# Four bias rows brought in as one 8 KB load and spread inside SBUF

### What does this kernel compute?

```python
x = x + attn(layernorm(x), ctx_1024, in_proj_weight, in_proj_bias, out_w, out_b)   # 16 heads of 32, model width 512
h = layernorm(x) @ weight @ aux_weight1 @ aux_weight2
x = x + tanh(h + bias)
# inside attn: kp = k @ w_k.T + b_k;  vp = v @ w_v.T + b_v;  out = ctx @ out_w.T + out_b
```

### Which lines change?

The four bias rows lie side by side in HBM and are brought as one load of 8 KB into one partition (`bias_rows`), third in the list. Four transfers then read a row of it 128 times, one copy for each partition; they wait on SyncE for the small load. `bo` and `bf` move up in the list, ahead of `w2.3`. `bias_rows` shares its space with `probs`, so ScalarE waits for all four transfers ahead of its first exponentials.

```diff
--- before.py
+++ after.py
@@ -60,8 +60,8 @@
 
 
 LOADS = """
-w0.0 w1.0 x0 wk.0 ctx wk.1 wk.2 wk.3 w1.1 w0.1 w0.3 w1.2 bk wv.1 w0.2 w1.3 wv.3 wv.2 wv.0 wo.0 wq.1 wq.3 wq.2 wq.0
-w2.0 w2.2 bv wo.2 bq w2.3 x3 w2.1 bo bf wo.3 x1 x2 wo.1
+w0.0 w1.0 rows x0 wk.0 ctx wk.1 wk.2 wk.3 w1.1 w0.1 w0.3 w1.2 bk wv.1 w0.2 w1.3 wv.3 wv.2 wv.0 wo.0 wq.1 wq.3 wq.2 wq.0
+w2.0 w2.2 bv wo.2 bq bo bf w2.3 x3 w2.1 wo.3 x1 x2 wo.1
 """
 ORDER = {
     "tensor": """
@@ -136,8 +136,7 @@
     return bank, dict(zip(order[len(DENSE_BANKS):], order))
 
 
-def build(nc, x, ctx_t_in, wq_in, wk_in, wv_in, b_q_in, b_k_in, b_v_in, wo_in, b_o_in, w0_in, w1_in, w2_in, b_f_in,
-          out):
+def build(nc, x, ctx_t_in, wq_in, wk_in, wv_in, b_q_in, bias_in, wo_in, w0_in, w1_in, w2_in, out):
     TILES = x.shape[0]
     KEYS = ctx_t_in.shape[2]
     SCALE = float(HD) ** -0.5
@@ -197,11 +196,14 @@
         ident = sb("ident", [P, P])
         minus_half = sb("minus_half", [P, SUB])
         b_k, b_v, b_o, b_f = (sb(n, [P, D]) for n in ("b_k", "b_v", "b_o", "b_f"))
+        BIASES = "kvof"
         b_q = sb("b_q", [P, C])
         x_sb = [sb(f"x_sb{t}", [P, SUB, D]) for t in range(TILES)]
         xn = sb("xn", [P, SUB, D])
         xn_t = [sb(f"xn_t{h}", [P, C, TOK], F32R) for h in (HI, LO)]
         q = sb("q", [P, C, PAIRS, TOK], F32R)
+        with ExitStack() as boot:
+            bias_rows = sb("bias_rows", [1, len(BIASES), D], where=boot)
         probs = sb("probs", [P, 2, SUB, HG, KEYS])
         probs_t = sb("probs_t", [P, 2, HG, TOK])
         zn_t_sb.append(sb("zn_t_lo", [P, SUB, C, P], F32R))
@@ -215,6 +217,7 @@
 
         in_w = {w: [sem(f"in_{w}{k}") for k in range(C)] for w in WEIGHTS}
         in_w["ctx"] = [sem("in_ctx")]
+        in_rows = sem("in_rows")
         in_b = {n: sem(f"in_b{n}") for n in "qkvof"}
         x_in = [sem(f"x_in{t}") for t in range(TILES)]
         ident_ready, constants_ready = sem("ident_ready"), sem("constants_ready")
@@ -354,15 +357,18 @@
         @block.sync
         def _(sp):
             weight_in = {"wq": wq_in, "wk": wk_in, "wv": wv_in, "wo": wo_in, "w0": w0_in, "w1": w1_in, "w2": w2_in}
-            rows = {"bk": (b_k, b_k_in), "bv": (b_v, b_v_in), "bo": (b_o, b_o_in), "bf": (b_f, b_f_in)}
+            spread = {"bk": b_k, "bv": b_v, "bo": b_o, "bf": b_f}
             for name in LOADS.split():
                 if name == "ctx":
                     sp.dma_start(raw["ctx"][:], ctx_t_in).then_inc(in_w["ctx"][0], 16)
                 elif name == "bq":
                     sp.dma_start(b_q[:], b_q_in).then_inc(in_b["q"], 16)
-                elif name in rows:
-                    dst, src = rows[name]
-                    sp.dma_start(dst[:], src.partition_broadcast(P)).then_inc(in_b[name[1]], 16)
+                elif name == "rows":
+                    sp.dma_start(bias_rows[:], bias_in).then_inc(in_rows, 16)
+                elif name in spread:
+                    sp.wait_ge(in_rows, 16)
+                    sp.dma_start(spread[name][:], bias_rows[:, BIASES.index(name[1])].unsqueeze(1)
+                                 .to_broadcast([1, P, D])).then_inc(in_b[name[1]], 16)
                 elif name[0] == "x":
                     t = int(name[1:])
                     sp.dma_start(x_sb[t][:], x[t]).then_inc(x_in[t], 16)
@@ -429,6 +435,9 @@
 
             def exps(t, n):
                 c, s = divmod(n, SUB)
+                if (t, n) == (0, 0):
+                    for b in BIASES:
+                        act.wait_ge(in_b[b], 16)
                 wait(act, max_done, UNITS, t, n)
 
                 wait(act, ready["T"], C * PAIRS, t if c >= 2 else t - 1, ((c - 2) * PAIRS + PAIRS - 1) % (C * PAIRS))
@@ -788,11 +797,12 @@
             "x": np.ascontiguousarray(mine.transpose(0, 2, 1, 3)),
             "ctx_t": by_rows(ctx[core // parts].T),
             "wq_t": by_chunks(w_in[0:D].T), "wk_t": by_chunks(w_in[D:2 * D].T), "wv_t": by_chunks(w_in[2 * D:].T),
-            "b_q": np.ascontiguousarray(b_in[0:D].reshape(C, P).T), "b_k": np.ascontiguousarray(b_in[D:2 * D]),
-            "b_v": np.ascontiguousarray(b_in[2 * D:]),
-            "wo_t": by_chunks(np.asarray(L0_xattn_out_w).T), "b_o": np.asarray(L0_xattn_out_b),
+            "b_q": np.ascontiguousarray(b_in[0:D].reshape(C, P).T),
+            "biases": np.stack([b_in[D:2 * D], b_in[2 * D:], np.asarray(L0_xattn_out_b),
+                                np.asarray(L0_ffn_bias)])[None],
+            "wo_t": by_chunks(np.asarray(L0_xattn_out_w).T),
             "w0_t": by_chunks(np.asarray(L0_ffn_weight).T), "w1": by_chunks(L0_ffn_aux_weight1),
-            "w2": by_chunks(L0_ffn_aux_weight2), "b_f": np.asarray(L0_ffn_bias),
+            "w2": by_chunks(L0_ffn_aux_weight2),
         }
 
     maps = [lay_out(core) for core in range(CORES)]
```

### What did one profiled run look like?

How to read it: one execution, slowest core, us unless ns; L and a number is a source line. 1 busy time by engine, 2 the same in 40 slices (tenths; PEclk the granted TensorE clock), 3 DMA queues, 4 the chain that set the end, 5 groups by cost and what they waited for, 6 DMA issues and landing times.

```text
span 170.5 us, 3130 instructions; the slowest of 8 cores (168.9 to 170.5 us)
## 1 busy us (share of the span) xinstructions
PE 153.2 (90%) x984; PEld 126.7 (74%) x984; DVE 132.9 (78%) x261; ACT 113.0 (66%) x387; POOL 86.6 (51%) x83
## 2 busy tenths in 40 slices
PE   6947998199959998999999999999999999899991
PEld 6625785099849997788879779787897886588890
DVE  0859999999999699977686869887799497357563
ACT  4057499636856498987988998877998645211421
POOL 8458567499788582683263545433434254112300
PEclk9999999959995999999999999999999999999999
DMA  4899999998100000000000001000000100110113
GB/s 146 212 294 342 284 300 270 229 110 300 43 0 4 0 0 0 6 0 2 4 0 0 0 6 61 2 0 4 0 0 6 62 0 0 62 62 4 53 72 123
DMA packets 6784, 13.05 MB, mean 77 GB/s; under 512 B 880, under 2 KB 1136, under 8 KB 6768
## 3 DMA queue, kind: packets, MB, share of 16 engines
q1 hardware_dynamic: 6768, 12.85, 26.0%
HBM read 10.75 MB, written 2.10 MB: 75 GB/s over the span
## 4 chain that ended last, share of the span: by engine, by line
PE 58%; DVE 19%; DMA 7%; issue 6%; SPq 5%; ACT 3%; DVEq 1%; POOL 0%; ACTq 0%
PE ps L604 35%; PE ps L699 7%; DMA w_raw<-in_w 7%; PE ps L713 6%; PE ps L728 5%; SPq L371 4%; PE ps L627 4%; DVE q L532 3%; DVE keys L286 2%; DVE neg_max L509 2%; DVE wo_hi L272 2%; DVE st L556 1%; DVE xn L293 1%; ACT q L459 1%; DVE w_hi L272 1%
## 5 line engine op out<-in xcount | busy, mean ns | idle before, releaser
L406 POOL TENSOR_TENSOR probs<-probs,rden 128x512 f32<-128x512 f32 x32 | 33.9, 1058 | 36.8 <-DVE rden L514 36.8
L436 ACT ACTIVATE probs<-ps,neg_max 128x128 f32<-128x128 f32 x128 | 45.4, 374 | 7.4 <-DVE neg_max L509 5.9
L436 ACT ACTIVATION_READ_ACCUMULATOR probs<-ps,neg_max 128x1 f32 x128 | 27.0, 211 | 0.0
L509 DVE TENSOR_REDUCE neg_max<-ps 128x4 f32<-128x512 f32 x32 | 21.6, 683 | 5.4 <-PE ps L699 4.9
L604 PE MATMUL ps<-xn_t,wq_hi 128*128 128x256 f32 x128 | 22.1, 297 | 3.7 <-POOL wq_lo L277 3.6
L604 PEld LDWEIGHTS ps<-xn_t,wq_hi 128*128 128x128 f32 x128 | 18.2, 199 | 5.2 <-issue 4.8
L699 PE MATMUL ps<-keys,q 128*128 128x256 f32 x128 | 21.9, 293 | 0.0
L459 ACT ACTIVATE q<-ps,b_q 64x256 fp32r<-64x256 f32 x32 | 15.1, 472 | 7.4 <-PE ps L604 6.2
L713 PE MATMUL ps<-ident,probs 128*128 128x128 f32 x128 | 19.9, 279 | 0.0
L699 PEld LDWEIGHTS ps<-keys,q 128*128 128x128 f32 x128 | 17.8, 189 | 2.2 <-issue 1.6
L604 PE MATMUL ps<-wo_hi,ctx_o 128*128 128x512 f32 x64 | 17.8, 399 | 0.6 <-ACT ctx_o L444 0.6
(11 more groups left out here) (108 smaller groups left out, 321.0 us busy)
## 6 DMA issues: line engine op xcount, KB each, us to landing
w_raw<-in_w SPq DMA_DIRECT2D x8, 256.0 KB, 11.6
x_sb<-in_x SPq DMA_DIRECT2D x4, 512.0 KB, 15.1
out_y<-work SPq DMA_DIRECT2D x7, 256.0 KB, 2.2
w_raw<-in_w_t SPq DMA_DIRECT2D x4, 256.0 KB, 9.0
wk_raw<-in_wk_t SPq DMA_DIRECT2D x4, 256.0 KB, 8.4
wv_raw<-in_wv_t SPq DMA_DIRECT2D x4, 256.0 KB, 11.6
wo_raw<-in_wo_t SPq DMA_DIRECT2D x4, 256.0 KB, 14.5
wq_raw<-in_wq_t SPq DMA_DIRECT2D x4, 256.0 KB, 13.2
```

What stands on the lines that cost most here:

```text
L406: nc.gpsimd.tensor_tensor(probs[:, c % 2, s], probs[:, c % 2, s], rden[:, n].unsqueeze(2).to_broadcast([P, HG, KEYS]), ALU.mult).then_inc( ...
L436: last = nc.scalar.activation(probs[:, c % 2, s, h], ps[:, SCORE_BANKS[s], h * KEYS:(h + 1) * KEYS], ACT.Exp, bias=neg_max[:, n, h:h + 1], ...
L509: nc.vector.tensor_reduce(neg_max[:, n], by_head(ps[:, SCORE_BANKS[n % SUB]]), AX.X, ALU.max, negate=True).then_inc(max_done, 1)
```

### How fast was the old version?

| | before |
|---|---|
| time, median of 3 runs | 173.26 us (172.95 to 173.65) |
| time of the profiled execution | 172.29 us |
| its span, slowest core | 170.5 us |
| PE, DVE, ACT, POOL busy | 90%, 78%, 66%, 51% of the span |
| DMA queue q1 | 6768 packets, 12.85 MB, 26.0% of 16 engines |
| chain of waits | PE 58%, DVE 19%, DMA 7%, issue 6%, SPq 5%, ACT 3% |

### What was predicted before the run?

Loads just ahead of a gapless VectorE bound the first 45 us, then matmuls in fixed order, so load delay passes to the end. Four 9 us spreads delay w2.1 to 69 us, a 30 us slip: 173.3 + 30 = 203 us, 8 in 10 between 172.3 and 210.

### Did it help?

The kernel now needs 9.9% more time.

The changed kernel took 190.82 us (median of 4 runs, 189.52 to 191.29) against 173.45 us for the kernel before on the same chip: a ratio of 1.0987, 95% interval 1.0941 to 1.1033, or 17 us slower. Some executions are disturbed, as one of the four of the kernel before was (186.6 us): every ratio and its interval is of undisturbed executions alone, while a median in us is of all.

What follows compares the result with a forecast made beforehand.

Steps and rivals of the forecast that it cites:

- That a single source partition is slow: Bias spreads inside SBUF: one partition serves reads slowly, a spread taking about 9 us, between 2.9 and 12.
- Four spreads add 4 x 9 = 36, less about 1.6 for b_k and b_v as they are now: In-order load queue: four spreads ahead of w2.1 move its landing from about 34.8 to 69 us.
- Both slip by 30 us, and little is caught up: w2.1's cast on VectorE (39.28 us) and first exponentials (41.63 us) slip 30 us, nearly all reaching the end.
- That the queue and not ScalarE's new wait sets it: Load queue: all four spreads stand ahead of w2.3 and w2.1, so w2.1 lands at 69 us.
- Repeated reads of one row are slow already from HBM: Kernel before, b_o and b_f loads: landings 2.9 us apart, where full rate would take 0.75 us; engines at 92 GB/s.
- The way to the other side: Spreads at full rate, 0.75 us each: loads end 4 us sooner, kernel takes 172.0 us; chance of faster 0.15.

### Why was the prediction right on the direction and the cause, and 12 us too high?

The main cause of the measured outcome: the four transfers that copy a bias row to 128 partitions (the spreads) all read one SBUF partition, and from 38 to 52 us, with hardly anything else under way, such reads were served at 27 to 36 GB/s in all, whatever the 16 DMA engines could do (359 GB/s once they were through). The weight chunks w2.3 and w2.1, issued behind them, came late: the cast of w2.1 began at 59.97 us and not at 39.28 us. With the source alone changed to 128 partitions, the kernel took 172.68 us and not 190.82 us; with two source partitions, 0 and 64, it took 177.78 us, with 0 and 1 191.76 us.

**That a single source partition is slow: right.** The prediction bounded a spread between 2.9 us (two biases from HBM, by their landings) and 12 us (one engine's share of the best rate, 349 / 16 = 22 GB/s) and took 9 us, a choice within these bounds. Measured: b_o landed 9.7 us after b_v, b_f 7.0 us after b_o, and 28 GB/s would give 9.4 us. The 7.0 us is shorter; that a part of that spread ran beside the one ahead of it is argued, not shown. The Trainium skill ("SBUF — State Buffer", Door 1: The DMA port swizzle) measures 27.6 GB/s for partitions 0 to 3. An estimate from that figure, 262,144 B / 27.6 GB/s = 9.5 us a spread, agrees with the 9.7 us. What is limited is wider than the single partition that the prediction named: reads of partitions 0 and 1 together ran at 27 GB/s too.

**"Four spreads add 4 x 9 = 36, less about 1.6 for b_k and b_v as they are now": this step was mis-sized.** It put the landing of w2.1 at 69 us; it landed just before 60 us. The term that failed is the first two spreads, those of b_k and b_v. They were to move what stands behind them by 2 x (9 - 0.8) = 16.4 us (0.8 us is half of the 1.6), but b_v landed at 38.1 us where it had landed at 31.1 us, by these two rows of the kernel before: 7.0 us, 9.4 us less than priced.

```profile
18.06 0.67 SPq L365 DMA_DIRECT2D b_v<-in_b_v  x1
b_v<-in_b_v SPq DMA_DIRECT2D x1, 256.0 KB, 13.0
```

Most of the miss is the first of them. b_k itself landed 3.0 us later than before (20.7 against 17.7 us), and w2.2, the load just ahead of b_v, only 1.0 us later (30.96 against 29.91 us): so the first spread cost b_v some 1 us and the second some 6 us, where 8.2 us were priced for each. With only b_k spread inside SBUF and the other three rows read from HBM, w1.3 came 2 us later and the kernel took 174.54 us, a ratio of 1.0085. Two things made it cheap. The spread of b_k had full loads ahead of it and ran in some 6.4 us, between the first part of the load ahead landing (14.25 us) and its own last part (20.68 us), not in 9.4; why is open. And the loads behind it then came faster than before the change, at 360 GB/s and not 249 from 20 to 22 us, and by w2.2 some 2 of the 3 us were won back. The last two spreads stand back to back, with nothing to overlap but each other: 9.7 + 7.0 = 16.7 us against 18 priced. The rest, from b_f to w2.1, took 5.1 us where 3.7 were assumed: SyncE, held by the issues ahead, issued w2.1 only at 53.38 us. Together -9.4 - 1.3 + 1.4 = -9.3 us, which is the difference between 69.2 and 59.9.

**"Both slip by 30 us, and little is caught up": the slip of the cast of w2.1 and of the first exponentials was 20.7 and 20.9 us, and of that some 2 us came back.** The start of the first maximum on VectorE slipped by 20.5 us, that of the sixth by 19.0 us, and from there to the end the slip stayed at 19.0 us on the core shown, whose span grew from 170.5 to 189.5 us. The kernels' medians are 17.4 us apart; the two executions that were traced are 19.0 us apart (191.29 and 172.29 us).

**That the queue and not ScalarE's new wait sets it: right.** The biases were in at 54.8 us, the first exponentials began at 62.55 us. With the rows repeated from HBM, and the order and all waits of the change, the kernel took 173.35 us, as before.

**"Repeated reads of one row are slow already from HBM": right for most of the kernel before, not in general.** On its slowest core the windows ahead of the landing of b_o and b_f were at 92 and 113 GB/s; with 128 different rows they passed at 297 and 358 GB/s. But on core 0 of the kernel before the same windows had 309 and 304 GB/s, and with all four rows in one tensor and b_o and b_f earlier in the queue, the repeated rows of b_v, b_o and b_f passed at 268 to 344 GB/s. It did not matter for the time: 173.02 us with different rows, since VectorE works without a gap there and does not wait for the loads.

**The way to the other side.** The prediction's rival was that SBUF serves the reads at the full rate, for 172.0 us. The one partition did not. With 128 source partitions, where the reads do run at the full rate, the ratio was 0.9944, or 172.5 us: so that was about all there was to gain, 0.6% (0.1 to 1.0% by the interval).

### What carries over to other kernels?

Ask of every transfer how many partitions its source and its destination touch, not only how many bytes it has: here 256 KB from one partition took up to 9.7 us, where 256 KB from 128 partitions passed with the queue near 400 GB/s. In a queue that is served in order the price falls on what stands behind it, so two such transfers back to back cost nearly their whole length (16.7 us), while a single one in the midst of other loads made w1.3 behind it 2 us late. And before HBM reads are saved, look whether anyone waits for them: with the slow repeated HBM rows replaced by different ones the loads ended sooner (the last landed at 40.2 and not 45.5 us) and the time moved by less than the noise.

### What did the runs show that had not been expected?

- Two source partitions double the rate only if they lie apart: 61 to 67 GB/s with partitions 0 and 64, 27 GB/s with 0 and 1.
- The reads of one partition hold the issuing engine too: SyncE's issues of the two loads behind b_f took 9.34 and 9.40 us each, where the issues of the last loads before the change took 0.54 to 1.85 us for one or two. The Trainium skill ("DMA: Bandwidth & Descriptors", Back-pressure in remote DMA) says of remote transfers that a saturated destination port clogs the path back to the DMA engines. The trace shows a like thing inside one core, with a source and up to the issue: 9.34 and 9.40 us for one issue.
- TensorE had no work from 46 us on; the granted clock was 0.82 from 46 to 48 us and 0.50 (1.2 GHz) from 48 us, and still 0.50 at 56 to 58 us. In the kernel before, TensorE was busy for 0.01 us from 32 to 34 us, and the clock was 0.50 at 36 to 38 us and 1.00 (2.4 GHz) at 40 to 42 us.
- b_o and b_f repeated from HBM passed at 92 and 113 GB/s on the slowest core of the kernel before, at 309 and 304 GB/s on its core 0, and at 344 GB/s in the kernel with all rows in one tensor. The cause is open.
- The first of the four spreads took 6.4 us at most, 41 GB/s, where the later three took 25.8 us together, 30 GB/s (28.93 to 54.77 us, from the first part of the load ahead landing to the last part of b_f). The cause is open.
